# TensorE's warm-up products ahead of x: 60 small bf16 products in place of 10 f32 products

## The diff under test

The 4 and 6 f32 products of 128 columns over `ones` become 16 and 44 bf16 products of 128 columns over `dense`, a bf16 tile that VectorE fills at the start. The wait for `dense` moves from `keep_warm` to the head of TensorE's program, and the wait for `ones` (filled by GpSimd) behind the first 16 products. An f32 product takes two weight loads and two matmul instructions, a bf16 product one of each: 40 instructions become 120, so that all that follows stands 80 instructions later in TensorE's program. `keep_warm` late in the program keeps its numbers of products.

```diff
-WARM = (4, 6)
+WARM = (16, 44)
 KEEP_WARM = (2, 3)
...
             def keep_warm(products):
-                pe.wait_ge(dense_made, 1)
                 for _ in range(products):
                     pe.matmul(banks[0][:], dense[:, 0:P], dense[:], start=True, stop=True)
 
             def warm(products):
                 for _ in range(products):
-                    pe.matmul(banks[0][:, 0:P], ones[:], ones[:], start=True, stop=True)
-
+                    pe.matmul(banks[0][:, 0:P], dense[:, 0:P], dense[:, 0:P], start=True, stop=True)
+
+            pe.wait_ge(dense_made, 1)
+            warm(WARM[0])
             pe.wait_ge(ones_made, 1)
-            warm(WARM[0])
             pe.wait_ge(cond_norm_in, 16)
```

## What the kernel has to compute

```python
# layer 0: a gated MLP with a conditioned norm, quantised before the second product
scale = cond @ norm_w.T + 1.0
h = x * (scale[:, None, :] * rsqrt(mean(x * x, -1) + 1e-6))
val, gate = split(h @ up_w.T, 2)                 # up_w: 2048 x 256
h = val * gelu(gate)
x = act_quant(h) @ weight_quant(down_w).T + x    # down_w: 256 x 1024

# layer 1: an adapter whose weights are made for each sequence from its condition
Wd_b = Wd + 0.1 * (cond @ Wdd.T + bdd)           # Wdd: 32768 x 64, read whole by every core
Wu_b = Wu + 0.1 * (cond @ Wdu.T + bdu)           # Wdu: 32768 x 64, read whole by every core
down = relu(x @ Wd_b.T + bd)
x = x + down @ Wu_b.T + bu
```

## Where the time went without the edit

| what | us |
|---|---|
| time, median of 3 runs | 77.17 (76.89 to 77.41) |
| the profiled execution's own time | 76.99 |
| span of the profiled (slowest) core, first to last instruction | 74.7 |
| spans of the eight cores | 73.0 to 74.7 |
| TensorE matmuls busy | 63.4 (85% of the span) |
| VectorE busy | 44.0 (59%) |
| DMA, share of the chain that ended last | 53% |
| moved by DMA | 21.70 MB, mean 290 GB/s |

### Its profile

The page is one execution under the profiler, slowest core; times in us unless marked ns, Lnnn a source line. Parts: engine busy times, 40 slices in busy tenths (PEclk is TensorE's granted clock), DMA queues, the critical chain, the costliest instruction groups (busy, mean ns, idle before and its releaser), DMA issues.

```text
span 74.7 us, 1236 instructions; the slowest of 8 cores (73.0 to 74.7 us)
## 1 busy us (share of the span) xinstructions
PE 63.4 (85%) x441; PEld 39.8 (53%) x441; DVE 44.0 (59%) x86; ACT 30.1 (40%) x52; POOL 21.1 (28%) x38
## 2 busy tenths in 40 slices
PE   4799399499999998999999998999999587819640
PEld 4697356283787482765838355755683046104330
DVE  2112198485999883459999686966371831284620
ACT  6106396749077089788843076703202000000000
POOL 5100702880003304040270400459900404000910
PEclk9999999999999999999999999999999999999995
DMA  0969999999899999999999999999999999984202
GB/s 6 137 215 290 314 278 338 346 342 311 281 360 342 360 338 325 346 338 368 346 333 289 377 355 346 320 342 338 342 360 325 316 342 318 305 293 182 82 0 70
DMA packets 4183, 21.70 MB, mean 290 GB/s; under 512 B 465, under 2 KB 850, under 8 KB 2130
## 3 DMA queue, kind: packets, MB, share of 16 engines
q1 hardware_dynamic: 4178, 21.63, 87.7%
HBM read 21.11 MB, written 0.52 MB: 289 GB/s over the span
## 4 chain that ended last, share of the span: by engine, by line
DMA 53%; PE 24%; SPq 8%; DVE 5%; issue 3%; ACT 3%; DVEq 0%
DMA chunk<-in_gen_w 53%; PE bank_g L601 7%; PE bank L551 4%; PE bank L553 3%; PE bank L552 3%; SPq L195 3%; PE bank L578 2%; SPq L202 2%; ACT hid L307 2%; DVE peak L408 2%; PE bank_t L567 2%; PE bank L634 2%; SPq L206 1%; DVE quant L422 1%; DVE hid L400 1%
## 5 line engine op out<-in xcount | busy, mean ns | idle before, releaser
L189 POOL TENSOR_TENSOR w<-columns,base 128x256 f32<-128x256 f32 (+2 forms) x14 | 11.8, 851 | 39.6 <-DVE columns L463 26.2
L601 PE MATMUL bank_g<-chunk,cond_blocks 128*32 128x512 f32 (+1 forms) x128 | 16.2, 583 | 3.6 <-DMA chunk<-in_gen_w 3.6
L463 DVE STREAM_TRANSPOSE columns<-bank_g 128x512 f32<-128x512 f32 x14 | 10.0, 711 | 8.8 <-PE bank_g L601 8.6
L551 PE MATMUL bank<-up_hi,h_lo 128*128 128x512 f32 x32 | 13.3, 415 | 1.2 <-DVE up_lo L169 1.0
L553 PE MATMUL bank<-up_hi,h_hi 128*128 128x512 f32 x32 | 12.5, 391 | 0.0
L552 PE MATMUL bank<-up_lo,h_hi 128*128 128x512 f32 x32 | 12.5, 390 | 0.0
L551 PEld LDWEIGHTS bank<-up_hi,h_lo 128*128 128x128 f32 x32 | 6.0, 188 | 5.0 <-issue 2.7
L287 ACT ACTIVATE gelu<-bank,rms 128x512 f32<-128x512 f32 x8 | 5.5, 689 | 6.8 <-PE bank L553 5.8
L400 DVE TENSOR_TENSOR hid<-gelu,bank 128x512 f32<-128x512 f32 x8 | 5.4, 681 | 3.9 <-ACT gelu L287 3.5
L601 PEld LDWEIGHTS bank_g<-chunk,cond_blocks 128*32 128x32 f32 x128 | 2.6, 108 | 8.4 <-DMA chunk<-in_gen_w 5.7
L553 PEld LDWEIGHTS bank<-up_hi,h_hi 128*128 128x128 f32 x32 | 6.0, 188 | 1.4
(11 more groups left out here) (81 smaller groups left out, 73.2 us busy)
## 6 DMA issues: line engine op xcount, KB each, us to landing
chunk<-in_gen_w SPq DMA_DIRECT2D x15, 1024.0 KB, 20.2
up_raw<-in_up_w SPq DMA_DIRECT2D x4, 512.0 KB, 9.1
down_raw<-in_down_w SPq DMA_DIRECT2D x1, 1024.0 KB, 19.4
shared_sb<-in_shared_rows SPq DMA_DIRECT2D x1, 512.5 KB, 17.4
x_in<-in_x_rows SPq DMA_DIRECT2D x1, 512.0 KB, 7.0
chunk<-in_gen_w SPq DMA_DIRECT2D x1, 512.0 KB, 17.1
chunk<-in_gen_w SPq DMA_DIRECT2D x2, 256.0 KB, 17.3
out<-out_sb SPq DMA_DIRECT2D x1, 256.0 KB, 3.4
```

The lines of the kernel that those rows point to most:

```text
L189: engine.tensor_tensor(w1[:, matrix, :, :, cols], made.rearrange("p n (k b) -> p b k n", k=K), shared, ALU.add).then_inc(placed, 1)
L463: dve.transpose(columns[:, q % COPIES, cols], portion_ps[q][:, cols]).then_inc(portion_turned, 1)
L551: pe.matmul(bank[:], lo, up_hi[:, piece, k, :], start=(k == 0), stop=False)
L601: last = pe.matmul(portion_ps[q][own, 0:steps * TILE], cond_blocks[:], chunk[:, slot, first:first + steps, own], start=True, stop=True, ti ...
```

## Measured

The kernel now needs 1.0% less time.

The changed kernel took 76.44 us (median, 76.06 to 77.39) where the kernel before took 77.03 us (76.89 to 77.41): ratio 0.9895, 95% interval 0.9845 to 0.9944. A second, larger measurement of the same two kernels gave 76.47 against 76.97 us, ratio 0.9941 (0.9913 to 0.9969). The change is worth about half a microsecond, and it is a gain. A ratio is not the quotient of the two medians beside it, since the ratios leave out the executions that fell into a slower state, while the medians are of all.

The account below looks back on a forecast made before the run. The prediction took the transfer of the generator weights, not TensorE, to set the end, with the added warm-up work fitting in idle time. The sum was 77.17 + 0.0 us; it predicted 77.15 us, between 76.5 and 78.0 us.

Parts of the forecast that it names:

- Some tenths of a microsecond: At the transposes of x: a TensorE that enters them faster gains some tenths of a microsecond there.
- The transfer of the chunks takes the lead back: From the transposes to the end: the queue of generator weight chunks takes back TensorE's gain, leaving 77.17 + 0.0 us.
- Transposes begun at 11.3 us: If products cost twice the price, 6.8 us, the transposes of x begin 2.5 us late; the chunk queue absorbs this.
- The strongest way to a slower time: Behind the last chunk: 80 added instructions move an instruction-loading stop there, about 78.6 us; slower by over 1% had chance 0.13.
- The price of a bf16 product: In the warm-up: about 0.08 us each, so 16 take 1.2 us and 44 take 3.4 us, ending ahead of x.

## Review

### Why the prediction was wrong

The prediction was 77.15 us, no change, in a range of 76.5 to 78.0 us. Measured were 76.44 against 77.03 us (0.9895, 0.9845 to 0.9944), and 76.47 against 76.97 us in a larger repeat (0.9941, 0.9913 to 0.9969).

**The main cause of the outcome.** The time is that of the slowest of eight cores, and on the slow cores of the kernel before the last pieces of the generator weights come in late, so that the last product starts late. The change makes such late cores rarer: 37% of the core spans were 74 us or more before, 15% after it, and the mean span fell from 73.70 to 73.35 us. Two parts of the change do this, each by itself: TensorE at its upper clock when x comes, with the program left in its place (ratio 0.9906), and TensorE's program moved back by 32 instructions (0.9954 with no product added, and 0.9933 with short bf16 products and the clock late on all eight cores). Both together, which is the change, give no more (0.9941). That much is shown.

What the two share, and what the kernel before lacks, is that a 16 KB block of TensorE's program is moved before the last pieces come in, at 55.7 to 63.6 us on nearly all cores, where before has it at 64.9 to 67.0 us on five of eight. With the block put at 66.2 to 67.9 us on all cores in a kernel with an early clock, the gain was gone (1.0032, 59% of the spans at 74 us or more). The waits that put it there slowed TensorE as well: with the same waits and an early block the time was 1.0002 (0.9970 to 1.0034), an interval that overlaps the other, though the spans part (73.66 against 74.00 us in the mean, 25% against 59% at 74 us or more). That the late block is the link is thus the best supported reading, argued and not shown: some cores were late with an early block, and how one block could hold a piece back stays open.

**"Some tenths of a microsecond" for a TensorE that enters the transposes faster: mis-sized.** The term was read from the slowest core, the only one whose clock was already up when x came, and it stopped at the transposes. On the other seven cores of that same execution 512 columns started every 0.43 us until 15.5 to 16.8 us, and every 0.23 us after the change. The term was about 2 us at the first portion of the generator (from 19.0 to 20.0 us down to 16.6 to 17.7 us), not tenths. The Trainium skill, "TensorE: Matmul & The Clock Gate", Part 1, gives half rate as the default state and sustained activity as what lifts it; the trace agrees in that a warm-up that ran on until x came left all eight cores at the upper level, and one that stopped 1.0 to 2.3 us short of x left seven at the lower. Why the eighth, with a stop of 1.4 us, was up stays open.

**The transfer of the chunks takes the lead back, so that the sum is 0.0: the step that failed.** It is right in kind. Of the lead of 2 us, 0.35 us of mean span were left. The changed kernel lost nothing when TensorE was held at a granted clock of 0.81 for 15 us in the middle on one die (76.44 us, and 76.47 us with far less of it or none), and the kernel with an idle gap kept in the warm-up, whose first portion came as late as 20.3 us, was as fast (0.9933). The lead of TensorE is therefore not by itself what the gain is made of. But the prediction took the landing of the last piece as something that a change far ahead of it would leave where it was. On core 0 of before it came so late that the last portion started at 69.06 us after an idle wait of 0.52 us; with TensorE's program moved by 32 instructions and the same old warm-up it started at 68.33 us, without a wait, on the core with the same start (first portion at 19.96 us against 19.97 us). A transfer that bounds the end can itself move by some tenths, and here it moved enough to take about 0.5 us off the slowest core.

**Transposes begun at 11.3 us would be absorbed too.** The changed kernel did not put this to the test. In a kernel where they began at 11.3 to 11.9 us the time was 79.79 against 76.75 us; but there TensorE's clock then fell to the lower level for 6.8 us, and 224 instructions of waits followed, so that the first portion came at 21.8 to 22.8 us. That much lateness is not covered; what 2.5 us of it alone would cost is not shown.

**The strongest way to a slower time, a stop for instruction loading behind the last chunk, did not occur.** In the changed kernel a block of TensorE's program is indeed moved right behind the last piece, at 68.3 to 69.1 us on all eight cores, where before moves none. It cost little if anything: from the start of the last portion to the end of the span the eight cores took 4.90 to 5.08 us, and 4.91 to 4.97 us before. What the prediction did not consider is the block ahead of it, which the change moved from 60.6 to 67.0 us to 55.7 to 57.1 us. The Trainium skill, "Runtime: NRT & Kernel Launch", Instruction fetch mechanics, states that blocks of 16 KiB are fetched ahead and that crossing into one is mostly hidden; the 16 KB packets agree in size, and no wait for one was seen at the end.

**The price of a bf16 product** was put at 0.08 us from transposes late in the kernel. The 44 took 4.88 us on the slowest core, 0.11 us each, so they run up to the transposes of x, which begin 0.4 us later in the mean (8.4 to 9.5 us against 7.9 to 9.3 us). The measured 76.44 us lies 0.06 us below the range, whose lower bound was 76.5 us.

### What to carry to other kernels

Look at one of the other cores before a row of the slowest core is taken for the kernel: here the page showed the one core of eight whose TensorE was already fast. Tell TensorE's clock by the spacing of equal products when the clock column shows 1.00 everywhere. Where a transfer sets the end, do not take its landing as fixed: a change far ahead of it moved it here by some tenths of a microsecond. Ask what is moved beside its last pieces (here a block of the program, as the best supported reading and not as a shown cause). An earlier engine alone is worth only the part that the transfer leaves, here about 0.5 of 2 us.

### What the runs showed of the hardware

The column of the granted clock read 1.00 over stretches in which 512 columns took 0.43 us and over others in which they took 0.23 us. In one measurement all eight cores of the changed kernel were granted 0.81 from 22 to 24 us on, for 15 us on one die and 5 us on the other, and in the profiled execution of the next measurement of the same kernel none was. The Trainium skill, "TensorE: Matmul & The Clock Gate", Part 1, puts 13/16 (0.81) down to a current limit of a die with three or more busy cores; these runs show the level, and also that eight busy cores do not always meet it and that it can end while TensorE is still busy. Waits on long raised semaphores are not free on TensorE: with 256 instructions of them spread over the up projection the time from the first portion to the last was 51.6 us on core 0 in place of 49.1 us (50.3 to 51.6 us over the cores; before 48.7 to 50.3 us, and 52.0 us on core 6, which waited for a chunk). With 64 instructions of them ahead of the transposes of x TensorE idled there for 1.9 to 3.0 us, and its granted clock fell to the lower level for 6.8 us.
